# Router coefficients laid out expert-major, and a mixture's closing steps placed one step behind its last combines

**Profiler page.** How to read it: one execution, slowest core, us unless ns; L and a number is a source line. 1 busy time by engine, 2 the same in 40 slices (tenths; PEclk the granted TensorE clock), 3 DMA queues, 4 the chain that set the end, 5 groups by cost and what they waited for, 6 DMA issues and landing times. The chain is left out here.

```text
span 893.3 us, 11412 instructions; the slowest of 8 cores (887.4 to 893.3 us)
## 1 busy us (share of the span) xinstructions
PE 661.6 (74%) x3707; PEld 517.9 (58%) x3707; DVE 591.5 (66%) x1349; ACT 459.7 (51%) x1077; POOL 281.0 (31%) x388
## 2 busy tenths in 40 slices
PE   1967799996986529999999537629713698972887
PEld 1756699995765418777778314424203586751665
DVE  3688677874597316777777758865999434534576
ACT  1364666662374408888888245428601222322775
POOL 2284000001384001111110098746478711022430
PEclk9987999999695859999999856758955556995789
DMA  3630000000000123234442000001120311006021
GB/s 84 178 73 1 1 1 1 2 1 1 3 1 1 22 42 48 43 49 48 47 47 38 1 0 0 0 2 31 44 53 12 88 27 22 2 1 188 7 57 44
DMA packets 65066, 29.28 MB, mean 33 GB/s; under 512 B 27304, under 2 KB 62064, under 8 KB 65008
## 3 DMA queue, kind: packets, MB, share of 16 engines
q1 hardware_dynamic: 58608, 26.75, 15.9%
q10 hardware_dynamic: 6400, 1.81, 1.0%
HBM read 25.06 MB, written 3.49 MB: 32 GB/s over the span
## 5 line engine op out<-in xcount | busy, mean ns | idle before, releaser
L858 DVE TENSOR_TENSOR ffn_hl<-ffn_hf,ffn_hh 128x512 fp32r<-128x512 f32 x160 | 118.6, 774 | 51.2 <-ACT ffn_hh L949 49.4
L943 ACT ACTIVATE ffn_hf<-psum,b1T 128x512 f32<-128x512 f32 x160 | 108.6, 685 | 66.8 <-PE psum L75 65.6
L75 PE MATMUL psum<-ffn_xh,ffn_w1h 128*128 128x512 f32 x160 | 68.0, 425 | 37.8 <-DVE ffn_hl L858 37.8
L949 ACT ACTIVATE ffn_hh<-ffn_hf 128x512 fp32r<-128x512 f32 x160 | 95.6, 623 | 0.0
L75 PE MATMUL psum<-ffn_xl,ffn_w1h 128*128 128x512 f32 x160 | 65.9, 412 | 0.0
L75 PE MATMUL psum<-ffn_xh,ffn_w1l 128*128 128x512 f32 x160 | 65.5, 409 | 0.0
L75 PE MATMUL psum<-ffn_hh,ffn_w2h 128*128 128x512 f32 x160 | 65.2, 408 | 0.0
L75 PE MATMUL psum<-ffn_hh,ffn_w2l 128*128 128x512 f32 x160 | 64.2, 401 | 0.0
L75 PE MATMUL psum<-ffn_hl,ffn_w2h 128*128 128x512 f32 x160 | 63.9, 399 | 0.0
L903 POOL TENSOR_TENSOR ffn_w1l<-expert_w,ffn_w1h 128x512 fp32r<-128x512 f32 x8 | 10.3, 1294 | 163.2 <-ACT ffn_w2h L934 163.2
L594 DVE TENSOR_TENSOR attn_pTl<-psum,attn_pTh 128x512 fp32r<-128x512 f32 x64 | 42.3, 684 | 28.8 <-ACT attn_pTh L685 28.8
(11 more groups left out here) (362 smaller groups left out, 1831.2 us busy)
## 6 DMA issues: line engine op xcount, KB each, us to landing
ffn_coef_rows<-coef_scratch SPq DMA_DIRECT2D x8, 1024.0 KB, 29.0
expert_w<-in_L_ffn_w_dram SPq DMA_DIRECT2D x2, 1024.0 KB, 7.8
expert_w<-in_L_ffn_w_dram SPq DMA_DIRECT2D x8, 256.0 KB, 7.6
gd_expert_w<-in_L_ffn_w_dram SPq DMA_DIRECT2D x2, 1024.0 KB, 7.9
gd_expert_w<-in_L_ffn_w_dram SPq DMA_DIRECT2D x8, 256.0 KB, 7.4
ffn_coef_rows<-coef_scratch SPq DMA_DIRECT2D x8, 256.0 KB, 4.9
X<-in_x_dram SPq DMA_DIRECT2D x4, 256.0 KB, 7.1
L_blocks<-sc_Lt SPq DMA_DIRECT2D x32, 32.0 KB, 1.7
```

Of the source, the lines that this page charges most:

```text
L75: ins = pe_nc.tensor.matmul(out, a, b, start=(start and n == 0), stop=(stop and n == 2), skip_group_check=skip)
L858: nc.vector.tensor_tensor(hl[:, n % 2, c, :], hf[:, c, :], hh[:, n % 2, c, :].bitcast(F32), ALU.subtract)\
L943: nc.scalar.activation(hf[:, c, :], psum[:, HB[c], :], ACT.Relu, bias=W.b1T[:, e * FC + c:e * FC + c + 1]).then_inc(hf_ready, 1)
L949: nc.scalar.activation(hh[:, n % 2, c, :], hf[:, c, :], ACT.Copy).then_inc(hh_ready, 1)
```

**Timings so far.**

| what | value |
|---|---|
| time, median of 3 runs | 896.34 us (894.7 to 896.36) |
| the profiled execution: time of its slowest core from first to last instruction (span) | 893.3 us (cores 887.4 to 893.3) |
| its own time on the metric | not recorded |
| busy: PE, DVE, ACT, POOL | 661.6, 591.5, 459.7, 281.0 us |
| granted TensorE clock, mean, this core | 0.823 of full |
| DMA packets under 512 B, under 2 KB, all | 27304, 62064, 65066 |

**Task.**

```python
def _L1_ffn_ref(x, gate_w, gate_b, w1, b1, w2, b2):      # E, K, F = 8, 2, 512
    gate = jax.nn.softmax(xf @ gate_w + gate_b)
    topv, topi = jax.lax.top_k(gate, K)
    topv = topv / topv.sum(-1, keepdims=True)
    combine = (jax.nn.one_hot(topi, E) * topv[..., None]).sum(1)
    def body(acc, p):
        w1e, b1e, w2e, b2e, ce = p
        h = jax.nn.relu(xf @ w1e + b1e)
        return (acc + (h @ w2e + b2e) * ce[:, None], None)
x = x + 0.5 * _L1_ffn_ref(_layernorm(x), ...)            # before and after the delta attention
x = x + _L1_attn_ref(_layernorm(x), ...)                 # the delta attention begins with row statistics of x
```

**Change tried.** The second mixture's coefficient tile becomes partitions x experts x tiles, so that the scratch has one expert's 16 (ffn2: 4) rows of 128 tokens side by side; a load then reads one contiguous piece of 8 KB (2 KB) for each partition instead of 16 (4) pieces of 512 B that lie 4 KB apart. The load's bytes stay 1 MB (256 KB). In ffn1 the transposes back, the addition and the row statistics of groups 0, 1 and 2 move into the steps 29, 30 and 31, behind `combine` of that step on VectorE and behind the first `down` of that step on TensorE, with PSUM banks 6 and 7 in place of 0 to 3. In ffn2, with one group, they stay behind the last step.

```diff
--- before.py
+++ after.py
@@ -182,7 +182,8 @@
         self.lg, self.ex = sb("logits", [P, T, E]), sb("exps", [P, T, E])
         self.one, self.two, self.tmp = (sb(n, [P, T, E]) for n in ("one", "two", "tmp"))
         self.top, self.tot, self.pick = (sb(n, [P, T]) for n in ("top", "total", "pick"))
-        self.coef = sb("coef", [P, T, E])
+        self.coef = sb("coef", [P, T, E] if biases else [P, E, T])
+        self.coef_flat = self.coef[:].rearrange("p a b -> p (a b)")
         self.coefT = sb("coefT", [T * E, P])
         if biases:
             self.bdiag = sb("bdiag", [T * E, T * D])
@@ -262,7 +263,8 @@
         chain.link(v.tensor_tensor(one[:], one[:], ex[:], ALU.mult))
         chain.link(v.tensor_reduce(self.tot[:], one[:], AX.X, ALU.add))
         chain.link(v.reciprocal(self.top[:], self.tot[:]))
-        v.scalar_tensor_tensor(self.coef[:], one[:], 0.5, self.each(self.top[:]), ALU.mult, ALU.mult)\
+        v.scalar_tensor_tensor(self.coef[:].rearrange("p e t -> p t e"), one[:], 0.5, self.each(self.top[:]),
+                               ALU.mult, ALU.mult)\
             .then_inc(self.coef_ready, 1)
         dve.wait_ge(self.coef_ready, 1)
 
@@ -337,8 +339,7 @@
 
         nc = self.nc
         pe.wait_ge(self.coef_ready, 1)
-        nc.tensor.transpose(self.psum[0:self.tiles * E, self.CT, 0:P], self.coef[:].rearrange("p t e -> p (t e)"),
-                            self.ident[:]).then_inc(self.ct_ready, 1)
+        nc.tensor.transpose(self.psum[0:self.tiles * E, self.CT, 0:P], self.coef_flat, self.ident[:]).then_inc(self.ct_ready, 1)
 
     def tensor_bias(self, pe, g):
 
@@ -826,7 +827,7 @@
     with ExitStack() as ctx:
         sb = lambda n, s, dt=F32: ctx.enter_context(nc.sbuf_tensor(f"{name}_{n}", s, dt))
         sem = Semaphores(ctx, nc, name)
-        HB, YB = (0, 1, 2, 3), (4, 5)
+        HB, YB, BB = (0, 1, 2, 3), (4, 5), (6, 7)
         ro = Router(ctx, sem, nc, name, X, mv, ident, psum, W.rank, W.gw[:], W.gb[:])
         G = ro.groups
         STEPS = E * G
@@ -881,19 +882,24 @@
                 for c in range(FC):
                     low(0, c)
                 ro.vector_second(dve, chain)
+                def finish(g):
+
+                    dve.wait_ge(back_ready, g + 1)
+                    x = ro.rows(g)
+                    nc.vector.tensor_tensor(x, psum[:, BB[g % 2], :].rearrange("p (t d) -> p t d", d=D), x, ALU.add)\
+                        .then_inc(x_done, 1)
+                    if out is None:
+                        dve.wait_ge(x_done, g + 1)
+                        chain.link(row_stats(nc, chain, last, mv[:, g * GT:(g + 1) * GT], x))
+
                 for n in range(STEPS):
                     if n + 1 < STEPS:
                         for c in range(FC):
                             low(n + 1, c)
                     combine(n)
-                for g in range(G):
-                    dve.wait_ge(back_ready, g + 1)
-                    x = ro.rows(g)
-                    nc.vector.tensor_tensor(x, psum[:, HB[g % 4], :].rearrange("p (t d) -> p t d", d=D), x, ALU.add)\
-                        .then_inc(x_done, 1)
-                    if out is None:
-                        dve.wait_ge(x_done, g + 1)
-                        chain.link(row_stats(nc, chain, last, mv[:, g * GT:(g + 1) * GT], x))
+                    if n > STEPS - G:
+                        finish(n - (STEPS - G) - 1)
+                finish(G - 1)
 
             @block.gpsimd
             def _(pool):
@@ -913,9 +919,8 @@
                     if e >= 2:
 
                         sp.wait_ge(y_used, (e - 1) * G)
-                    src = coef_dram.rearrange("(t e) p -> e t p", e=E)[e:e + 1]
-                    sp.dma_start(cb[:, e % 2, :].rearrange("p (o t q) -> p o t q", o=1, q=P),
-                                 src.partition_broadcast(P)).then_inc(cb_loaded[e % 2], 16)
+                    src = coef_dram[e * ro.tiles:(e + 1) * ro.tiles].rearrange("t p -> (t p)")
+                    sp.dma_start(cb[:, e % 2, :], src.partition_broadcast(P)).then_inc(cb_loaded[e % 2], 16)
                 if out is not None:
                     for g in range(G):
                         tiles = slice(g * GT, (g + 1) * GT)
@@ -993,6 +998,17 @@
                     if c == FC - 1:
                         ins.then_inc(y_ready, 1)
 
+                def back(g):
+
+                    pe.wait_ge(total_ready, (E - 1) * G + g + 1)
+                    if g >= 2:
+
+                        pe.wait_ge(x_done, g - 1)
+                    for t in range(GT):
+                        tok = slice(t * P, (t + 1) * P)
+                        ins = nc.tensor.transpose(psum[:, BB[g % 2], tok], total[:, g, tok], ident[:])
+                    ins.then_inc(back_ready, 1)
+
                 ro.tensor_front(pe)
                 for c in range(FC):
                     up(0, c)
@@ -1004,14 +1020,10 @@
                         if n + 1 < STEPS:
                             up(n + 1, c)
                         down(n, c)
-                for g in range(G):
-                    pe.wait_ge(total_ready, (E - 1) * G + g + 1)
-                    if g >= 4:
-                        pe.wait_ge(x_done, g - 3)
-                    for t in range(GT):
-                        tok = slice(t * P, (t + 1) * P)
-                        ins = nc.tensor.transpose(psum[:, HB[g % 4], tok], total[:, g, tok], ident[:])
-                    ins.then_inc(back_ready, 1)
+                        if c == 0 and n > STEPS - G:
+
+                            back(n - (STEPS - G) - 1)
+                back(G - 1)
 
 
 H, KD, VD = 4, 32, 64
```

**After the run.** Faster: a run takes 2.3% less time than it did.

The changed kernel takes 875.02 us, median, against 896.35 us for the kernel before: 21.3 us less, ratio 0.9766 with a 95% interval of 0.9747 to 0.9785.

The account below looks back on a forecast made before the run. The prediction took TensorE to set the pace in the first top-2 mixture's steps, behind an unhidden wait for the first coefficient load. Terms 21 + 2.5 + 2 = 25.5 us took 896.3 to about 871 us, range 865 to 878 (8 in 10).

Parts of the forecast that it names:

- The first wait: Ahead of the first top-2 mixture's steps: first coefficient load lands in 8 us, VectorE goes on about 21 us earlier.
- case against itself: First coefficient load: 128 broadcast reads collide or use fewer DMA engines, load takes twice 29 us, near 921 us; slower 0.04.
- The closing steps: End of the first use: VectorE's closing work, 2.04 us a group, moves into the last steps; one group, 2 us, gained.
- hides behind TensorE in step 29: First use, step 29: group 0's closing work, 2.04 us on VectorE, is hidden by TensorE's work.
- the second's delays the last step: First use: group 1's closing work, between the last two combines, delays the last by what it saves.
- The second use: Second use of the mixture: VectorE's 5.95 us wait for a 256 KB load; landing in half the time saves 2.5 us.
- The later loads: Coefficient loads after the first: mostly hidden already, so their shorter time brings little.
- The sum: Whole kernel: 21 + 2.5 + 2 = 25.5 us gained, from 896.3 to about 871 us.

**Why the prediction was right on the time, and wrong in two of its steps.**

**The outcome.** The kernel became 21.3 us faster (896.35 to 875.02 us) because the first coefficient load of the first top-2 mixture no longer holds up VectorE and, behind it, TensorE. Eight cores' median start of the first combine (VectorE's first use of the coefficients) moved from 329.4 to 305.2 us, 24.1 us earlier. With the expert-major layout alone the same wait went (5.25 to 7.61 us were left of some 30), and the four cores of that run that reached the mixture at about 300 us, as in the kernel before, ended at 858.4 to 863.5 us. What held the load up was for the most part the 4 KB distance between its pieces of 512 B, of which the change made one piece of 8 KB. The moved closing steps took 7.4 us back. The forecast was 871 us, and its range of 865 to 878 holds the time, in part by luck: two misses went against each other.

**The first wait: the size was right, the reason for the most part not.** The prediction took 21 us off, from the landing of another 1 MB load (7.8 us, pieces of 2 KB), and named only the size and number of the pieces, 2048 of 512 B, as what made the load slow. The load landed in 4.7 us, median, and the term was 24.1 us. But the pieces were not the main reason. The kernel before with 128 B of padding behind each row of the scratch keeps all 2048 pieces, which then lie 5 KB apart instead of 4 KB, and its first wait is 9.5 to 11.7 us instead of 28.7 to 30.8. The changed kernel, made to read 512 B pieces 640 B apart, waits 8.0 to 10.6 us; the same kernel with them 4 KB apart waits 30.4 to 32.3 us. So the 4 KB distance is worth about 20 us of the 24, and the joining of 16 pieces into one of 8 KB the other 4. The windows over the wait show it in the rate; first the kernel before, 4 KB apart:

```profile
299.00:329.00 30.00, 3.57 (x16) 2.55 (x14) 0.11 (x1) 4.14 (x7) 0.00 (x0) 0.60 0.27 38
```

then the same with its rows padded, 5 KB apart:

```profile
318.00:328.70 10.70, 3.57 (x16) 2.55 (x14) 0.03 (x1) 4.14 (x7) 0.00 (x0) 0.80 0.41 118
```

and the changed kernel, in one piece of 8 KB:

```profile
299.50:304.40 4.90, 3.55 (x16) 2.53 (x14) 0.00 (x0) 4.13 (x7) 0.00 (x0) 1.00 0.80 284
```

The last two numbers are the DMA engines' busy share and GB/s: 38, 118 and 284 GB/s while the same 1 MB load is awaited (with the start of the next load the windows hold 1.1, 1.3 and 1.4 MB). In the slow load the engines are busy for only 27% of the time in the mean; whether a few of them work all the time or all of them little is not shown. The Trainium skill, DMA: Bandwidth & Descriptors, section Latency and other measured facts, tells of a copy whose rows lay 4 MiB apart and which ran at half of its rate until 4 KiB were added to that distance (192 B did not help); it puts this down to streams that fall on the same HBM channel, as an inference. The runs here agree in kind, at a distance a thousand times smaller, where 1 KB more between pieces took 20 us off the wait; that it is a channel no run here shows.

The prediction's case against itself, broadcast reads that "collide at one place in memory", was expected of the changed kernel; an effect of the places in memory was there, but in the kernel before, and the change took it away.

**The closing steps: wrong in sign.** The closing steps are, for each group of tokens, the transpose back of its total, the addition to X and the row statistics. The prediction said that the first group's "hides behind TensorE in step 29" and that one group's 2 us are gained. Moving them cost 7.4 us by the median of the cores. With only this part changed the kernel was slower by 1.06% (interval 0.54% to 1.58%), and from the total of step 28 (the first group's sum over all experts, which is final there) to the next stage it took 28.3 to 31.2 us against 22.6 with only the layout changed. The step that failed counted VectorE's time and left out TensorE's order. The transpose back of a group's total stood behind a step's first `down` (TensorE's second product), and VectorE writes that total behind all four `low` (its low parts) of the same step. TensorE, the engine that sets the pace there, stood 1.9 to 2.7 us for it in each of three steps, and ran none of the matmuls behind it meanwhile. On the slowest core it then ran at a granted clock of 0.53, near 1.2 GHz, for 3.6 us. A step with such a wait took 8.2 us at the full clock and 9.7 us with the fall, against 5.6. With the transpose behind the fourth `down` of the same step all eight cores took 20.9 us for that stretch, 1.7 less than with the closing steps left at the end: that is the 2 us of the prediction, once the place is right. VectorE's work then goes as the prediction had it: the first group's costs 0.5 us, the second's delays the last step by 1.9, and 4.1 us go behind it.

**The second use.** The prediction gave 2.5 us, for a 256 KB load that lands in half the time. The stretch from its last row statistics to the end went from 73.7 to 70.2 us in the median of the cores, but from 73.2 to 73.0 on the slowest ones; the wait itself from 7.0 to 4.7, and from 5.95 to 5.92. The load's median landing went from 4.9 to 4.1 us, so it did not halve; the term came near the 2.3 us of the median wait, and was nothing on the cores that set the end of these two profiled executions. What the rest of the 3.5 us is stays open.

**The later loads.** The prediction had the later loads' shorter time bring little, and that held: up to step 28 the gain grew from 24.1 to 24.9 us.

**The sum.** In medians over the cores the parts are 24.1 for the first wait, 0.8 for later loads, -7.4 for the closing steps and 4.4 for all that follows: 21.9 us, with 25.5 forecast. The range held because the first wait gave 3 us more, and the second use 1 to 2 more, than was taken for them, against 9 us missed at the closing steps. That these offset each other is luck; the prediction had a reason for neither.

**What to carry to other kernels.**

When a load of many pieces is slow, look at how far apart they lie before counting them: 4 KB was the bad distance here (of the larger distances only 4 and 5 KB were tried), and padding the rows of the scratch is a test of a line or two. When work is put into another engine's stream, find for each engine when its input is written in that very step, the engine that sets the pace first; put it behind the last thing that is ready anyway. VectorE, off the pace, carried 2 us more in a step for 0.5 us; a wait of 1.9 us on TensorE cost a step 2.6 us, and 4.1 where its clock fell behind it.

**What the runs showed of the hardware.**

- The same 1 MB, broadcast from DRAM to 128 partitions in 2048 pieces of 512 B, makes VectorE wait 28.7 to 32.3 us with the pieces 4 KB apart (three kernels), 9.5 to 11.7 us at 5 KB and 8.0 to 10.6 us at 640 B. In one piece of 8 KB for each partition it is 5.0 to 8.5 us (three kernels).
- On one core 1.9 us without a matmul, after more than 100 us of nearly full activity at a granted clock of 1.00, were followed by 3.6 us at 0.53, and the step took 9.7 us instead of 5.6. On the seven other cores the clock stayed at 1.00 behind the same wait (a step of 8.2 us); on six of them it fell behind the second.
- Issuing two of the 1 MB loads took SyncE's queue 8.95 us in the kernel before and 0.82 us in the changed one.
